# Reordered work at the stage changes of a LoRA MLP and expert-LoRA kernel on one core

## The chip, the core and the metric

One core of a Trainium2 chip. TensorE (PE) multiplies into PSUM banks; ScalarE (ACT) and VectorE (DVE) compute; GpSimd (POOL) and SyncE (SP) mainly issue DMAs here. Every engine runs its own instructions in the order written and waits on semaphores. The metric is the device time of one execution in microseconds, lower is better.

## The reference, cut to what matters

```python
def lora_add(base, inp, A, B):            # one adapter of 16 per sequence
    t = einsum('bri,bni->bnr', A[lora_indices], inp)
    return base + einsum('bor,bnr->bno', B[lora_indices], t) * 0.5
gate = lora_add(x @ W_gate.T, x, A_gate, B_gate)      # 2048 x 1024 -> 2752
up   = lora_add(x @ W_up.T,   x, A_up,   B_up)
act  = silu(gate) * up
x1   = x + lora_add(act @ W_down.T, act, A_down, B_down)
logits = x1 @ Wr.T + 5 * one_hot(language)            # 8 experts
gates  = softmax over the top 2 of logits, 0 elsewhere
h = einsum('btd,erd->bter', x1, A)
out = x1 + x1 @ W.T + 2 * einsum('bter,bte,eor->bto', h, gates, B)
```

x is 8 sequences of 256 tokens by 1024, all in fp32.

## The kernel before

The tokens are worked through in two halves of 1024 (two chunks of 512). Each half goes through three stages: GATE (gate and up, 22 pairs of 128-row weight tiles), DOWN (12 pairs) and OUT (5 pairs). In GATE and OUT, pair 0 holds the rank projections (A of the adapters, or of the experts with the router).

A pair is a two-by-two block product, done with seven block products instead of eight (Strassen-Winograd): products 1, 2, 5, 6, 7, 4, 3, written `(pair, product)` in the code and pair.product here, as 0.6. Products 1, 6, 7 and 4 add up one after the other in bank a; after 1, 6 and 7 the running sum has to be copied out of the bank (`keep` on ACT, tiles `xb<-chain`) before the next product of the same pair may add to it. Product 2 has bank c, 5 bank b, 3 bank d. Each operand is an fp32 block (`xr` for tokens, `stage` for weights) or a sum of blocks. It is split into two rounded parts: ACT writes the high part (`xv_hi`, `wv_hi`), DVE subtracts it to get the low part (`xv_lo`, `wv_lo`), and PE runs three matmuls of 128x128 by 128x512 (high-high, low-high, high-low) for each of four k tiles. A product of GATE or OUT is thus 12 matmuls; one of the last third of DOWN has 9.

The order is written out by hand in `schedule` (line 50) and `down_schedule` (line 88): lists of products (`P`), of rank terms (`L`, one matmul into the bank of an output quarter 11, 22, 21, 12) and of special steps. All engines walk the same lists. For each product in the list, ACT runs `keep` (of products 1, 6, 7), then `ahead`, which rounds the weight block four products further on (a ring of four, `WRING`), and then extra work hung on that step. DVE does likewise: `take_v` (at product 6, adds bank b to the kept sum), `ahead` (low part of the weight block four products on, then the sums of weight blocks for later products), then extras.

At the start of GATE and OUT the token operands also have to be made once per half. The table `PREPARE` (line 225) says behind which step operands 6, 7, 4 and 3 are made: DVE sums blocks of `xr` (`x_sum`), ACT rounds (`round_xs`), DVE subtracts (`split_xs`). The order of the first products is 0.1 0.2 1.1 1.2 0.5 1.5 0.6 1.6 0.7 1.7 0.4 1.4 0.3 in GATE and 0.1 1.1 0.5 1.5 0.2 1.2 0.6 1.6 0.7 1.7 0.4 in OUT. Operand 4 is made behind 1.5 in GATE and behind 1.2 in OUT; in both the next step on ACT is the copy of 0.6's bank.

Pair 0's results in GATE are ranks: `take_c` (line 1487) and `take_d` (line 1504) add banks c and d to kept sums into `xr`, ACT masks them per sequence (`mask_ranks`, line 1158, eight copies of 32x256 behind 0.3), rounds them (`round_ranks`, behind 2.1), DVE splits them (`split_ranks`, behind 1.3). `load_lb`, `round_lb` and `split_lb` bring B of the adapters into `lbw`, one buffer. The first rank terms, of pair 1, need both; they stand behind 2.6.

`bank_a` (line 432) is one of two PSUM banks by the parity of the pair, in all stages. In DOWN the rank part is gathered in `ldown`, scaled, rounded (`round_ldown`) and split (`split_ldown`, line 1627) for the up terms `B`, the first of which stands behind 8.7.

SP issues the loads (`load`, `load_x`, `load_ranks`), POOL the small constant loads, the gather of B and the stores.

Of the kernel before, what the change touches and what calls it, by code (L numbers as in the profile page):

```python
# [6 lines left out]
D = 1024  # L7
F = 2752
KT = D // P
# [215 lines left out]
PREPARE = ({(0, 2): 6, (1, 2): 7, (1, 5): 4, (1, 6): 3}, {}, {(1, 1): 6, (1, 5): 7, (1, 2): 4, (1, 6): 3})  # L225
# [73 lines left out]
def cond_resid_kernel(nc, x_t, w_gu, w_down, a_gu, b_gu, a_down, b_down, w_out, a_exp, b_exp, w_route,  # L299
                      adapter_of, language_of, identity, seq_scale, expert_no, out):  # L300
    with ExitStack() as ctx:
# [130 lines left out]
        def bank_a(p):  # L432
            return chain_b[:, p % 2, :]
# [9 lines left out]
        def bank_of(st, p, j):  # L443
            if st == DOWN and j in (5, 3):
                return bank_d if p % 2 else bc[:, 0, :]
            return {2: bank_c(p), 5: bank_b(p), 3: bank_d}.get(j, bank_a(p))
# [4 lines left out]
        stage_in = [sem(f"stage_in{i}") for i in range(RING)]  # L451
        rank_in = sem("rank_in")
# [107 lines left out]
        def _(pool):  # L560
# [39 lines left out]

            pool.dma_start(scale_of[:, :], seq_scale).then_inc(const_in, 16)
# [50 lines left out]
        def _(sp):  # L652
# [55 lines left out]
            load(0, 0, w_gu[GU - 1])  # L708
            for k in range(KT):
                load_x(0, 0, k)  # L710
# [101 lines left out]
        def _(pe):  # L812
# [3 lines left out]
            def bank_free(half, st, p, j):  # L816

                g = pair_no(half, st, p)
                if st == OUT and (p, j) in ((0, 1), (1, 1), (0, 5), (1, 5), (0, 2), (1, 2), (0, 3)):
                    end = PAIRS[DOWN] - 2  # L820
                    pe.wait_ge(evicted, evicted_no(half, *{(0, 1): (end, 4), (1, 1): (end + 1, 4), (0, 5): (end, 3),
                                                          (1, 5): ("L", LAST_GROUP), (0, 2): (end, 2),
                                                          (1, 2): (end + 1, 2), (0, 3): (end + 1, 3)}[p, j]))
                if j == 1 and (p >= 2 or (st == GATE and half)):
                    pe.wait_ge(a_read, g - 1 if p != 0 else g)
# [90 lines left out]
            def rank_term(half, p, which):  # L916
# [8 lines left out]
                bank = {11: bank_c(p), 22: bank_b(p), 21: bank_a(p), 12: bank_d}[which]  # L925
# [3 lines left out]
            def expert_term(half, q, which):  # L929
# [5 lines left out]
                bank = {11: bank_c(q), 22: bank_b(q), 21: bank_a(q), 12: bank_d}[which]  # L935
# [76 lines left out]
        def _(sc):  # L1012
# [3 lines left out]
            def round_w(half, st, p, j):  # L1016
# [5 lines left out]
                if j in (1, 2, 4):  # L1022
# [92 lines left out]
            def keep(half, st, p, j):  # L1115
# [33 lines left out]
                copy(buf(s, f, c), bank_a(p)).then_inc({1: p1_read, 6: u2_read, 7: u3_read}[j], 1)  # L1149
# [8 lines left out]
            def mask_ranks(half):  # L1158

                g = pair_no(half, GATE, 0)  # L1160
                sc.wait_ge(v_ready, v_before(half, GATE) + VS)
                for c in range(CHUNKS):
                    sc.wait_ge(b_read if c else a_read, g + 1)
                    for side in range(2):
                        rows = slice(64 * c + 32 * side, 64 * c + 32 * side + 32)
                        for b in range(2):
                            cols = slice(b * SEQ, (b + 1) * SEQ)
                            last = copy(xr[0:32, c, side * CH + b * SEQ:side * CH + (b + 1) * SEQ],
                                        buf(0, 1, c)[rows, cols], scale=scale_of[rows, b:b + 1])
                    last.then_inc(rank_masked, 1)  # L1170

            def round_ranks(half):
                if half:
                    sc.wait_ge(lora_done, lora_no(half - 1, OUT, PAIRS[OUT] - 1, 12))
                for c in range(CHUNKS):
                    sc.wait_ge(rank_masked, CHUNKS * half + c + 1)
                    copy(ranks[0:32, 2 * c:2 * c + 2, :], xr[0:32, c, :].rearrange("p (g n) -> p g n", g=2)
                         ).then_inc(rank_rounded, 1)
# [51 lines left out]
            for half in range(HALVES):  # L1230
                if half == 0:
                    sc.wait_ge(const_in, 16 * 5)

                for kind, p, j in ORDER[GATE]:
                    g = pair_no(half, GATE, p)
                    if kind == "P":
                        if j in (1, 6, 7):
                            keep(half, GATE, p, j)
                        if (p, j) == (0, 4):
# [3 lines left out]
                            copy(buf(0, 1, 0), bank_a(0)).then_inc(a_read, 1)  # L1243
# [24 lines left out]
                    elif j == 12:  # L1268
                        mask_ranks(half)

                for kind, p, j in ORDER[DOWN]:
                    if kind == "P":
                        at = STEP[DOWN][(p, j)]
                        ahead(half, BEFORE[DOWN] + at)
# [5 lines left out]
                        if at == 5:  # L1280
                            round_ldown(half)
# [11 lines left out]
                for kind, p, j in ORDER[OUT]:  # L1293
# [37 lines left out]
                    elif kind == "L" and j == 21:  # L1331
                        output_complete(sc, half, OUT, p, 21)
                        if p == 0:
                            sc.wait_ge(v_ready, v_before(half, OUT) + VS)
                            copy(lt[0:EXPERTS, 0:CH], bank_a(0)[0:EXPERTS]).then_inc(a_read, 1)
                        elif (half, p) != LAST_PAIR:
                            if p >= 3:
                                sc.wait_ge(out_stored[p % 2][1][0], out_stores(half, p - 2))
                            copy(buf(p % 2, 1, 0), bank_a(p)).then_inc(a_read, 1)
# [6 lines left out]
        def _(dve):  # L1346
# [122 lines left out]
            def add_x1(half, p, which):  # L1469
# [6 lines left out]
                if which == (1, 0):  # L1476
                    dve.wait_ge(out_stored[p % 2][1][0], out_stores(half, p - 2))
                    output_complete(dve, half, OUT, p, 21)
                    add(x, x1, bank_a(p)).then_inc(a_read, 1)
# [6 lines left out]
            def take_c(half, st, p, dst=None):  # L1486
# [3 lines left out]
                dve.wait_ge(p1_read, g + 1)  # L1490
                add(x00 if dst is None else dst, x00, bank_c(p)).then_inc(c_read, 1)
# [11 lines left out]
            def take_d(half, st, p, dst=None):  # L1503
# [3 lines left out]
                dve.wait_ge(v_read, g + 1)  # L1507
                add(x01 if dst is None else dst, x01, bank_d).then_inc(d_read, 1)

            def act0(half, p):  # L1510
# [3 lines left out]
                times(x00, x00, bank_a(p)).then_inc(a_read, 1)  # L1514
# [7 lines left out]
            def split_ranks(half):  # L1522
                for c in range(CHUNKS):
                    both = xr[0:32, c, :].rearrange("p (g n) -> p g n", g=2)
                    dve.wait_ge(rank_rounded, CHUNKS * half + c + 1)
# [185 lines left out]
            for half in range(HALVES):  # L1711
                for kind, p, j in ORDER[GATE]:
                    if kind == "P":
                        if j == 6:
                            take_v(half, GATE, p)
                            if 2 < p < PAIRS[GATE] - 1 and p % 2:
                                make_t(half, (p - 3) // 2, 6)
                        if half or (p, j) != first[0]:
# [30 lines left out]
                    elif j == 12:  # L1749
                        take_d(half, GATE, p, xr[:, 6, CH:NT] if p == 0 else None)  # L1750
# [4 lines left out]
                for kind, p, j in ORDER[DOWN]:  # L1755
                    if kind == "P":
                        at = STEP[DOWN][(p, j)]
                        if not with_up(p, j):
                            evict(half, p, j)
                        ahead(half, BEFORE[DOWN] + at)  # L1760
# [21 lines left out]
                        if at == 6:  # L1782
                            split_ldown(half)
# [127 lines left out]
```

## Time and profile before

| | us |
|---|---|
| median of three runs (lowest, highest) | 1628.57 (1628.4, 1629.15) |
| the profiled execution | 1628.41 |
| its span, first to last instruction | 1626.8 |

| engine | busy us | share of the span | instructions |
|---|---|---|---|
| PE | 1587.8 | 98% | 6904 |
| DVE | 1168.9 | 72% | 1810 |
| ACT | 667.6 | 41% | 1096 |
| POOL | 144.4 | 9% | 234 |

The mean granted TensorE clock is 0.992 of full. PE is busy in nearly every slice of the span, so the places where it stops are few and each can be looked up in the order of time.

### The profile page before, as it was taken

What the parts mean: (1) busy time and instruction counts of PE and PEld (TensorE: products, weight loads), DVE (VectorE), ACT (ScalarE), POOL (GpSimd) and SP (SyncE); (2) the same over time, 40 slices, a digit from 0 to 9 for tenths busy, and PEclk for the clock granted to TensorE, in tenths of its full rate; (3) what the DMA queues carried; (4) which work ended last, traced back from release to release, by engine and by line L of the source; (5) the groups of instructions that cost most, each with busy time, mean ns of one, the idle gap of its engine ahead of it and who ended that gap; (6) DMA issues with size and microseconds to landing.
All of it is one profiled execution on the core that took longest, in us unless ns stands there. A gap on an engine that the chain in (4) does not pass through costs nothing. (4 is left out here: it accounts for less than half of the span.)

```text
span 1626.8 us, 19934 instructions
## 1 busy us (share of the span) xinstructions
PE 1587.8 (98%) x6904; PEld 1300.8 (80%) x6904; DVE 1168.9 (72%) x1810; ACT 667.6 (41%) x1096; POOL 144.4 (9%) x234
## 2 busy tenths in 40 slices
PE   6999999999999999989999999999999999999899
PEld 5788888888878888778877888888888788878787
DVE  7776666666687868787596666666666979687964
ACT  5543333333352424344355433333334525243532
POOL 4011000000010000000200000000000100000010
PEclk9999999999999999999999999999999999999999
DMA  5235333333365534224632343333335645333243
GB/s 198 68 128 213 111 107 114 107 107 108 133 214 201 185 93 154 92 91 154 143 84 80 111 175 107 107 107 107 107 107 181 246 158 186 85 119 126 97 105 71
DMA packets 99782, 211.01 MB, mean 130 GB/s; under 512 B 9794, under 2 KB 42818, under 8 KB 99682
## 3 DMA queue, kind: packets, MB, share of 16 engines
q1 hardware_dynamic: 79104, 147.48, 27.0%
q0 software_dynamic: 20576, 62.25, 12.3%
q8 instruction: 56, 0.92, 0.2%
q14 instruction: 44, 0.36, 0.1%
q10 hardware_dynamic: 2, 0.00, 0.0%
HBM read 152.54 MB, written 60.03 MB: 131 GB/s over the span
## 5 line engine op out<-in xcount | busy, mean ns | idle before, releaser
L912 PE MATMUL chain<-xv_hi,wv_hi 128*128 128x512 f32 x864 | 344.1, 398 | 28.6 <-ACT xb L1014 16.0
L1348 DVE TENSOR_TENSOR wv_lo<-stage,wv_hi 128x512 fp32r<-128x512 f32 (+1 forms) x312 | 210.4, 676 | 200.5 <-ACT wv_hi L1014 199.7
L912 PE MATMUL chain<-xv_lo,wv_hi 128*128 128x512 f32 x864 | 341.6, 395 | 0.0
L912 PE MATMUL chain<-xv_hi,wv_lo 128*128 128x512 f32 x864 | 341.4, 395 | 0.0
L1014 ACT ACTIVATE wv_hi<-stage 128x512 fp32r<-128x512 f32 (+1 forms) x312 | 192.5, 618 | 332.5 <-PE cd L912 100.4
L1348 DVE TENSOR_TENSOR wv_lo<-sums,wv_hi 128x512 fp32r<-128x512 f32 (+1 forms) x234 | 158.4, 677 | 152.4 <-ACT wv_hi L1014 152.3
L1014 ACT ACTIVATE wv_hi<-sums 128x512 fp32r<-128x512 f32 (+1 forms) x234 | 144.1, 618 | 237.6 <-PE chain L864 94.1
L912 PEld LDWEIGHTS chain<-xv_hi,wv_hi 128*128 128x128 f32 x864 | 165.4, 191 | 68.2 <-ACT xb L1014 19.1
L1014 ACT ACTIVATE xb<-chain 128x512 f32<-128x512 f32 x171 | 101.8, 595 | 236.9 <-PE chain L912 134.7
L912 PEld LDWEIGHTS chain<-xv_hi,wv_lo 128*128 128x128 f32 x864 | 165.3, 191 | 35.4
L912 PEld LDWEIGHTS chain<-xv_lo,wv_hi 128*128 128x128 f32 x864 | 165.8, 192 | 34.6
L864 PE MATMUL chain<-xv_hi,wv_hi 128*128 128x512 f32 x352 | 138.3, 393 | 1.5 <-DVE xr L1351 1.5
L864 PE MATMUL chain<-xv_lo,wv_hi 128*128 128x512 f32 x352 | 137.2, 390 | 0.0
L864 PE MATMUL chain<-xv_hi,wv_lo 128*128 128x512 f32 x352 | 137.1, 389 | 0.0
L912 PE MATMUL cd<-xv_hi,wv_hi 128*128 128x512 f32 x320 | 125.3, 391 | 1.1 <-DVE xr L1351 1.1
L912 PE MATMUL cd<-xv_lo,wv_hi 128*128 128x512 f32 x320 | 124.8, 390 | 0.0
L912 PE MATMUL cd<-xv_hi,wv_lo 128*128 128x512 f32 x320 | 124.7, 390 | 0.0
L912 PE MATMUL bc<-xv_hi,wv_hi 128*128 128x512 f32 x304 | 119.0, 392 | 0.0
L912 PE MATMUL bc<-xv_lo,wv_hi 128*128 128x512 f32 x304 | 118.6, 390 | 0.0
L912 PE MATMUL bc<-xv_hi,wv_lo 128*128 128x512 f32 x304 | 118.5, 390 | 0.0
L1348 DVE TENSOR_TENSOR xv_lo<-xv_lo,xv_hi 128x1024 fp32r<-128x1024 f32 (+1 forms) x70 | 92.8, 1325 | 0.0
L584 POOL DMA_DIRECT2D act_dram<-xb x62 | 33.6, 542 | 638.5 <-DVE xb L1357 612.6
(151 smaller groups left out, 2500.6 us busy)
## 6 DMA issues: line engine op xcount, KB each, us to landing
stage<-w_gu SPq DMA_DIRECT2D x86, 512.0 KB, 4.4
xv_lo<-act_dram SPq DMA_DIRECT2D x28, 1024.0 KB, 5.6
act_dram<-xr POOLq DMA_DIRECT2D x92, 256.0 KB, 2.9
stage<-w_down SPq DMA_DIRECT2D x16, 1024.0 KB, 6.6
act_dram<-xb POOLq DMA_DIRECT2D x62, 256.0 KB, 2.3
xv_lo<-act_dram SPq DMA_DIRECT2D x14, 768.0 KB, 4.5
xb<-lb_dram SPq DMA_DIRECT2D x132, 64.0 KB, 4.5
xr<-x_t SPq DMA_DIRECT2D x32, 256.0 KB, 6.0
```

Of the source, the lines that this page charges most:

```text
L584: pool.dma_start(act_dram[half, i, REGION[j]], variant(j, i)).then_inc(stored[j], 16)
L864: mm = nc.tensor.matmul(bank_of(DOWN, p, j), wv[w][:, n % WRING, k * P:(k + 1) * P], x_operand(j, a, k), start=opens and k == 0 and (w, a) ...
L912: mm = nc.tensor.matmul(out_bank, wv[w][:, n % WRING, k * P:(k + 1) * P], x_operand(j, a, k), start=opens and first, stop=last, skip_group ...
L1014: return nc.scalar.activation(dst, src, ACT.Copy, **kw)
L1348: return nc.vector.tensor_tensor(dst, whole, high.bitcast(F32), ALU.subtract)
```

## The change

- GATE order: the rank terms of pair 1 stand ahead of 2.6 instead of behind it; 2.7 moves behind 3.1; 2.4 moves behind 3.2, and pair 2's terms around it. At the end of GATE all terms of the last pair stand behind 21.3 instead of the first three ahead of it.
- `PREPARE`: operand 4 is made behind 0.6 (so behind the copy of its bank, and on DVE behind `take_v` and `ahead` of 0.6), in GATE and in OUT.
- `bank_a`: in OUT the two banks change places. The waits of OUT's first two products on DOWN's last evictions change places with them, and GATE's first product of the second half waits for one bank a reader less.
- `mask_ranks` is cut in two halves of four copies, behind 0.4 and 1.4; `round_ranks` goes behind 0.3, `split_ranks` and pair 1's `round_lb` behind 2.1, its `split_lb` behind 1.3 (before: behind 2.2); `take_d` of pair 0 comes ahead of `ahead` of 0.3. The wait for the constants moves from ACT's start to `mask_ranks`.
- DOWN: `round_ldown` and `split_ldown` run at 9.6, ahead of that step's `ahead` (before: behind it at 9.6, and behind `ahead` of 8.2).
- Opening: the first weight tile is loaded in two halves, the second behind four token blocks. POOL's five constant loads wait for the last of the first eight token blocks.

```diff
-        at += products((1, 4), (0, 3)) + terms(0, 12) + products((2, 1), (1, 3), (2, 2), (2, 5), (2, 6))
-        at += terms(1, 11, 22, 21, 12) + products((2, 7), (3, 1)) + [("TAIL", 2, 0)] + products((2, 4), (3, 2))
-        at += terms(2, 11, 22, 21) + products((2, 3)) + terms(2, 12)
+        at += products((1, 4), (0, 3)) + terms(0, 12) + products((2, 1), (1, 3), (2, 2), (2, 5))
+        at += terms(1, 11, 22, 21, 12) + products((2, 6), (3, 1), (2, 7)) + [("TAIL", 2, 0)] + products((3, 2))
+        at += terms(2, 11, 22) + products((2, 4)) + terms(2, 21) + products((2, 3)) + terms(2, 12)
...
-        at += terms(p, 21) + products((q, 7), (p, 3)) + terms(p, 12) + products((q, 4)) + terms(q, 11, 22, 21)
-        return at + products((q, 3)) + terms(q, 12)
+        at += terms(p, 21) + products((q, 7), (p, 3)) + terms(p, 12) + products((q, 4), (q, 3))
+        return at + terms(q, 11, 22, 21, 12)
...
-PREPARE = ({(0, 2): 6, (1, 2): 7, (1, 5): 4, (1, 6): 3}, {}, {(1, 1): 6, (1, 5): 7, (1, 2): 4, (1, 6): 3})
+PREPARE = ({(0, 2): 6, (1, 2): 7, (0, 6): 4, (1, 6): 3}, {}, {(1, 1): 6, (1, 5): 7, (0, 6): 4, (1, 6): 3})
...
-        def bank_a(p):
-            return chain_b[:, p % 2, :]
+        def bank_a(st, p):
+            return chain_b[:, (p + (st == OUT)) % 2, :]
...
+            pool.wait_ge(x_in[0][KT - 1], 16)
             pool.dma_start(scale_of[:, :], seq_scale).then_inc(const_in, 16)
...
-            load(0, 0, w_gu[GU - 1])
-            for k in range(KT):
+            sp.dma_start(raw(0, 0, 0), w_gu[GU - 1, :, 0:CH]).then_inc(opening_in, 16)
+            for k in range(KH):
+                load_x(0, 0, k)
+            sp.dma_start(raw(0, 0, 1), w_gu[GU - 1, :, CH:D]).then_inc(stage_in[0], 16)
+            for k in range(KH, KT):
                 load_x(0, 0, k)
...
                 if j == 1 and (p >= 2 or (st == GATE and half)):
-                    pe.wait_ge(a_read, g - 1 if p != 0 else g)
+                    pe.wait_ge(a_read, g - 1)
...
+                        if (p, j) in ((0, 4), (1, 4)):
+                            mask_ranks(half, 1 - p)
+                        if (p, j) == (0, 3):
+                            round_ranks(half)
                         if (p, j) == (2, 1):
-                            round_ranks(half)
-                        if (p, j) == (1, 3):
                             round_lb(half, 0)
...
                         at = STEP[DOWN][(p, j)]
+                        if at == BEGIN_LAST + 5:
+                            round_ldown(half)
                         ahead(half, BEFORE[DOWN] + at)
...
+                        if (p, j) == (0, 3):
+                            take_d(half, GATE, p, xr[:, 6, CH:NT])
                         if half or (p, j) != first[0]:
                             ahead(half, STEP[GATE][(p, j)])
...
+                        if (p, j) == (2, 1):
+                            split_ranks(half)
                         if (p, j) == (1, 3):
-                            split_ranks(half)
-                        if (p, j) == (2, 2):
                             split_lb(half, 0)
-                        elif (p, j) == (2, 7):
+                        elif (p, j) == (2, 6):
                             act1(half, 1)
                             make_t(half, 0, 5)
...
+                        if at == BEGIN_LAST + 5:
+                            split_ldown(half)
                         ahead(half, BEFORE[DOWN] + at)
```

## Rows read from the trace of the kernel before

**Rows 1.** The page: engines; costliest matmul group (busy, mean ns); the chain, a stretch in OUT.

```profile
PE 1587.8 (98%) x6904; PEld 1300.8 (80%) x6904; DVE 1168.9 (72%) x1810; ACT 667.6 (41%) x1096; POOL 144.4 (9%) x234
...
L912 PE MATMUL chain<-xv_hi,wv_hi 128*128 128x512 f32 x864 | 344.1, 398 | 28.6 <-ACT xb L1014 16.0
...
1566.37 2.72 PE cd L912 x12
```

**Rows 2.** Timeline of PE, its stops: start us, us, what, [idle before it <- what ended it].

```profile
463.86 0.50 PE L926 MATMUL cd<-ranks,lbw 96*128 96x512 f32 x1 [0.92 <-DVE lbw L1348]
489.84 0.50 PE L864 MATMUL chain<-xv_hi,wv_hi 128*128 128x512 f32 x1 [0.27 <-DVE xr L1351]
661.41 0.50 PE L897 MATMUL chain<-ranks,xv_hi 96*128 96x512 f32 x1 [1.36 <-DVE ranks L1348]
731.95 0.80 PE L912 MATMUL chain<-xv_hi,wv_hi 128*128 128x512 f32 x1 [4.26 <-ACT xb L1014]
821.64 0.50 PE L912 MATMUL chain<-xv_hi,wv_hi 128*128 128x512 f32 x1 [0.69 <-ACT xb L1014]
846.31 0.50 PE L912 MATMUL chain<-xv_hi,wv_hi 128*128 128x512 f32 x1 [2.62 <-ACT xb L1014]
865.06 0.50 PE L912 MATMUL cd<-xv_hi,wv_hi 128*128 128x512 f32 x1 [0.53 <-DVE xr L1351]
880.90 0.50 PE L912 MATMUL chain<-xv_hi,wv_hi 128*128 128x512 f32 x1 [0.97 <-DVE xb L1357]
```

**Rows 3.** Windows: A:B length, busy us of PE (instructions), PEld, DVE, ACT, POOL, PEclk, DMA.

```profile
41.98:55.83 13.85, 13.85 (x48) 11.18 (x49) 10.47 (x15) 6.71 (x11) 0.00 (x0) 0.78 0.44 152
731.95:745.60 13.65, 13.65 (x48) 11.03 (x49) 11.07 (x17) 6.70 (x11) 0.00 (x0) 0.79 0.67 217
846.31:858.92 12.61, 12.61 (x48) 10.27 (x49) 10.38 (x15) 6.72 (x11) 0.00 (x0) 0.86 0.48 167
100.00:120.00 20.00, 20.00 (x89) 16.49 (x89) 14.97 (x23) 9.02 (x16) 1.62 (x3) 1.00 0.34 115
```

**Rows 4.** Timeline of ACT, then of DVE, at the start of OUT, first half.

```profile
725.44 1.14 ACT L1014 ACTIVATE wv_hi<-stage 128x512 fp32r<-128x512 f32 x2
731.32 0.58 ACT L1014 ACTIVATE xb<-chain 128x512 f32<-128x512 f32 x1
733.31 2.00 ACT L1014 ACTIVATE xv_hi<-xr 128x1024 fp32r<-128x1024 f32 x2
...
726.76 1.29 DVE L1348 TENSOR_TENSOR wv_lo<-stage,wv_hi 128x512 fp32r<-128x512 f32 x2
727.97 2.35 DVE L1354 TENSOR_TENSOR xr<-xr 128x1024 f32<-128x1024 f32 x2
732.65 0.68 DVE L1351 TENSOR_TENSOR xb<-xb,bc 128x512 f32<-128x512 f32 x1
...
733.85 0.69 DVE L1354 TENSOR_TENSOR sums<-stage,sums 128x512 f32<-128x512 f32 x1
```

**Rows 5.** Timeline of DVE at the last third of DOWN, first half.

```profile
655.31 0.69 DVE L1351 TENSOR_TENSOR xr<-xr,chain 128x512 f32<-128x512 f32 x1
659.10 0.42 DVE L1629 CAST ranks<-xb 32x512 fp32r<-32x512 f32 x1
```

**Rows 6.** Timeline of DVE around the first rank terms, second half.

```profile
870.35 0.69 DVE L1526 CAST ranks<-xr 32x1024 fp32r<-32x1024 f32 x1
872.99 1.21 DVE L1348 TENSOR_TENSOR ranks<-xr,ranks 32x1024 fp32r<-32x1024 f32 x1
878.71 0.68 DVE L1351 TENSOR_TENSOR xb<-xb,cd 128x512 f32<-128x512 f32 x1
880.15 0.69 DVE L1357 TENSOR_TENSOR xb<-xb,chain 128x512 f32<-128x512 f32 x1 [0.17 <-ACT xb L1260]
```

**Rows 7.** The opening: timeline of ACT, then of DVE.

```profile
15.28 1.34 ACT L1014 ACTIVATE stage<-xb 128x256 f32<-128x256 f32 x4 [0.25 <-DMA xb<-a_gu]
...
16.65 0.69 DVE L1351 TENSOR_TENSOR sums<-stage 128x512 f32<-128x512 f32 x1 [0.81 <-ACT stage L1014]
```

More of the change, by code:

```diff
@@ L451, in cond_resid_kernel @@
         stage_in = [sem(f"stage_in{i}") for i in range(RING)]
+        opening_in = sem("opening_in")
         rank_in = sem("rank_in")
@@ L820, in bank_free @@
                     end = PAIRS[DOWN] - 2
-                    pe.wait_ge(evicted, evicted_no(half, *{(0, 1): (end, 4), (1, 1): (end + 1, 4), (0, 5): (end, 3),
+                    pe.wait_ge(evicted, evicted_no(half, *{(0, 1): (end + 1, 4), (1, 1): (end, 4), (0, 5): (end, 3),
                                                           (1, 5): ("L", LAST_GROUP), (0, 2): (end, 2),
@@ L924, in rank_term @@
                     pe.wait_ge(v_read, pair_no(half, GATE, p) + 1)
-                bank = {11: bank_c(p), 22: bank_b(p), 21: bank_a(p), 12: bank_d}[which]
+                bank = {11: bank_c(p), 22: bank_b(p), 21: bank_a(GATE, p), 12: bank_d}[which]
                 nc.tensor.matmul(bank, lbw[0:96, f * 2 * P + c * P:f * 2 * P + (c + 1) * P], ranks[0:96, 2 * c + f, :],
@@ L934, in expert_term @@
                     pe.wait_ge(v_read, pair_no(half, OUT, q) + 1)
-                bank = {11: bank_c(q), 22: bank_b(q), 21: bank_a(q), 12: bank_d}[which]
+                bank = {11: bank_c(q), 22: bank_b(q), 21: bank_a(OUT, q), 12: bank_d}[which]
                 for w, a in PASSES:
@@ L1021, in round_w @@
                     sc.wait_ge(product_done, n - WRING + 1)
-                if j in (1, 2, 4):
+                if n == 0:
+                    sc.wait_ge(opening_in, 16)
+                    src = raw(half, 0, 0)
+                elif j in (1, 2, 4):
                     tile_arrived(sc, half, f2 if j == 4 and st != DOWN else f1)
@@ L1148, in keep @@
                         sc.wait_ge({(0, 0): c_read, (0, 1): d_read, (1, 1): b_read}[f, c], pair_no(half, OUT, 0) + 1)
-                copy(buf(s, f, c), bank_a(p)).then_inc({1: p1_read, 6: u2_read, 7: u3_read}[j], 1)
+                copy(buf(s, f, c), bank_a(st, p)).then_inc({1: p1_read, 6: u2_read, 7: u3_read}[j], 1)
             def act_tail(half):
@@ L1156, in act_tail, with mask_ranks @@
                     copy(xr[0:TAIL, 4, cols], xr[TAIL:2 * TAIL, 6, cols]).then_inc(tail_silu, 1)
[L1158 to L1170, printed above, removed]
+            def mask_ranks(half, c):
+                if half == 0:
+                    sc.wait_ge(const_in, 16 * 5)
+                sc.wait_ge(t_ready, t_before(half, GATE) + TS)
+                sc.wait_ge(v_ready, v_before(half, GATE) + V_PIECES[GATE][7] + 2)
+                sc.wait_ge(b_read if c else a_read, pair_no(half, GATE, 0) + 1)
+                for side in range(2):
+                    rows = slice(64 * c + 32 * side, 64 * c + 32 * side + 32)
+                    for b in range(2):
+                        cols = slice(b * SEQ, (b + 1) * SEQ)
+                        last = copy(xr[0:32, 1 - c, side * CH + b * SEQ:side * CH + (b + 1) * SEQ],
+                                    buf(0, 1, c)[rows, cols], scale=scale_of[rows, b:b + 1])
+                last.then_inc(rank_masked, 1)
             def round_ranks(half):
@@ L1174, in round_ranks @@
                     sc.wait_ge(lora_done, lora_no(half - 1, OUT, PAIRS[OUT] - 1, 12))
-                for c in range(CHUNKS):
-                    sc.wait_ge(rank_masked, CHUNKS * half + c + 1)
-                    copy(ranks[0:32, 2 * c:2 * c + 2, :], xr[0:32, c, :].rearrange("p (g n) -> p g n", g=2)
+                for n in range(CHUNKS):
+                    c = 1 - n
+                    sc.wait_ge(rank_masked, CHUNKS * half + n + 1)
+                    copy(ranks[0:32, 2 * c:2 * c + 2, :], xr[0:32, n, :].rearrange("p (g n) -> p g n", g=2)
                          ).then_inc(rank_rounded, 1)
@@ L1230, in _ @@
             for half in range(HALVES):
-                if half == 0:
-                    sc.wait_ge(const_in, 16 * 5)
                 for kind, p, j in ORDER[GATE]:
@@ L1242, in _ @@
                                 sc.wait_ge(out_stored[0][1][0], out_stores(half - 1, 4))
-                            copy(buf(0, 1, 0), bank_a(0)).then_inc(a_read, 1)
+                            copy(buf(0, 1, 0), bank_a(GATE, 0)).then_inc(a_read, 1)
                         if half or (p, j) != first[0]:
@@ L1279, in _ @@
                         at -= BEGIN_LAST
-                        if at == 5:
-                            round_ldown(half)
                         if at == 7:
@@ L1334, in _ @@
                             sc.wait_ge(v_ready, v_before(half, OUT) + VS)
-                            copy(lt[0:EXPERTS, 0:CH], bank_a(0)[0:EXPERTS]).then_inc(a_read, 1)
+                            copy(lt[0:EXPERTS, 0:CH], bank_a(OUT, 0)[0:EXPERTS]).then_inc(a_read, 1)
                         elif (half, p) != LAST_PAIR:
@@ L1338, in _ @@
                                 sc.wait_ge(out_stored[p % 2][1][0], out_stores(half, p - 2))
-                            copy(buf(p % 2, 1, 0), bank_a(p)).then_inc(a_read, 1)
+                            copy(buf(p % 2, 1, 0), bank_a(OUT, p)).then_inc(a_read, 1)
                         if p == PAIRS[OUT] - 1 and half + 1 < HALVES:
@@ L1478, in add_x1 @@
                     output_complete(dve, half, OUT, p, 21)
-                    add(x, x1, bank_a(p)).then_inc(a_read, 1)
+                    add(x, x1, bank_a(OUT, p)).then_inc(a_read, 1)
                     return
@@ L1490, in take_c @@
                 dve.wait_ge(p1_read, g + 1)
+                if p == 0:
+                    dve.wait_ge(v_ready, v_before(half, st) + V_PIECES[st][4] + 2)
                 add(x00 if dst is None else dst, x00, bank_c(p)).then_inc(c_read, 1)
@@ L1507, in take_d @@
                 dve.wait_ge(v_read, g + 1)
+                if p == 0:
+                    dve.wait_ge(v_ready, v_before(half, st) + VS)
                 add(x01 if dst is None else dst, x01, bank_d).then_inc(d_read, 1)
@@ L1513, in act0 @@
                 dve.wait_ge(silu0_done, (PAIRS[GATE] - 1) * half + p)
-                times(x00, x00, bank_a(p)).then_inc(a_read, 1)
+                times(x00, x00, bank_a(GATE, p)).then_inc(a_read, 1)
             def act1(half, p):
@@ L1522, in split_ranks @@
             def split_ranks(half):
-                for c in range(CHUNKS):
-                    both = xr[0:32, c, :].rearrange("p (g n) -> p g n", g=2)
-                    dve.wait_ge(rank_rounded, CHUNKS * half + c + 1)
+                for n in range(CHUNKS):
+                    c = 1 - n
+                    both = xr[0:32, n, :].rearrange("p (g n) -> p g n", g=2)
+                    dve.wait_ge(rank_rounded, CHUNKS * half + n + 1)
                     nc.vector.tensor_copy(ranks[64:96, 2 * c:2 * c + 2, :], both)
@@ L1748, in _ @@
                         act0(half, p)
-                    elif j == 12:
-                        take_d(half, GATE, p, xr[:, 6, CH:NT] if p == 0 else None)
+                    elif j == 12 and p:
+                        take_d(half, GATE, p)
                         if p == PAIRS[GATE] - 2:
@@ L1781, in _ @@
                             scale_ldown(half)
-                        if at == 6:
-                            split_ldown(half)
                         if at in (17, 18, 19, 20):
```

4 lines of the change are left out of this document (1 added, 3 removed).

## The prediction, made before the changed kernel was run

> **What bounds the kernel now.** I read the page's engine table first: PE is busy for 98% of the span, DVE for 72% [rows 1]. PE is the bound, and a change of order can only win where PE stops. So the second view is PE's timeline, in which I looked for rows that have idle time before them; the reader is to see how few they are and what ended each [rows 2]. The second half repeats the first: the stops of DOWN and OUT that are shown from the first half stand in the second half too, 803 us later, at nearly the same lengths; of GATE's start the second half is shown. There are four long stops, one per half at the start of GATE and of OUT, each ahead of product 0.7 and each ended by an ACT copy out of bank a (4.26 and 2.62 us are shown). Short ones: 1.36 ahead of the first up term in DOWN, 0.92 ahead of the last pair's first rank term and 0.27 a little later, 0.97 ahead of 3.1, 0.53 ahead of 1.3 (these in both halves), and 0.69 once, where the second half begins.
>
> The third view is windows over the four products 0.7, 1.7, 0.4, 1.4 that follow a long stop. A product of 12 matmuls takes 2.72 us at the full clock [rows 1], so four take 10.88. They take 13.85, 13.65 and 12.61, at a mean granted clock of 0.78, 0.79 and 0.86, against 1.00 in an undisturbed window [rows 3]: after a stop PE runs for a while at 1.2 instead of 2.4 GHz. A long stop is paid twice: 2.97, 2.77 and 1.73 us on top of the idle time.
>
> A stop's idle time is also understated a little: a matmul is drawn 0.398 us long [rows 1] while one follows the other every 2.72/12 = 0.23, so a stop that goes altogether gives its idle time plus 0.17.
>
> **The change, part by part.**
>
> *Operand 4 behind the copy of 0.6* (four places). Before, in OUT: DVE finishes two weight blocks at 726.76 to 727.97, then sums operand 4 from 727.97; ACT has rounded its weight blocks at 726.58 and then sits behind operand 4, so the copy of 0.6 starts at 731.32 and PE's 0.7 at 731.95, 0.63 later [rows 2, 4]. After: ACT copies 0.6 at once, about 726.6, so 0.7 follows 1.6 with no stop, at about 727.7. On DVE, three instructions now stand ahead of operand 4 that stood behind it: the first at 732.65, the third at 733.85, 0.60 apart, together 1.80 [rows 4]. The copy of 1.6 takes the old place of 0.6's: 731.32 + 1.80 = 733.12, and PE's 1.7 starts at 733.75. 0.7 ends at 727.69 + 2.72 = 730.41. So the stop is not gone: it moves from 0.7 to 1.7 and is 4.26 - 2.72 + 1.80 = 3.34 long, 0.92 shorter; in GATE of the second half 2.62 becomes 1.70. Behind it, one new small wait: the copy of 0.7 on ACT comes after a copy and a rounding (1.0, half of 731.32 to 733.31) and operand 3 (2.00), so 0.4 can start 1.0 + 2.0 + 0.63 = 3.63 after the copy of 1.6 starts, while PE is there 0.63 + 2.72 = 3.35 after it: 0.28 lost [rows 1, 4]. The cover for DVE's three instructions is PE's 0.7; without it they would cost their 1.80.
>
> The clock behind the moved stop: no row has a stop of 3.3 us. The nearest, 2.62, cost 1.73; 4.26 cost 2.77 [rows 2, 3]. I take 1.7, as one product of the four is now ahead of the stop; the ends are nothing and the 2.97 of the dearest window. For the 1.70 stop the ends are nothing (the 0.97 stop) and 1.73; I take half, 0.85. Gains: GATE first half 0.92 + 2.97 - 1.7 - 0.28 = 1.9; each OUT 0.92 + 2.77 - 1.7 - 0.28 = 1.7; GATE second half 0.92 + 1.73 - 0.85 - 0.28 = 1.5. Sum 6.8. With no fall of the clock it is 6.8 + 3 x 1.7 + 0.85 = 12.8; with 2.97 at three places and 1.73 at the fourth it is 6.8 - 3 x 1.27 - 0.88 = 2.1.
>
> The row says that the clock falls after each such stop. The Trainium skill ("TensorE: Matmul & The Clock Gate", Part 1) says that the monitor runs free of the kernel's start, so that one and the same stop can meet it at different moments; the windows agree in that like stops cost 2.97 and 2.77, and a somewhat shorter one 1.73. By that rule each of the three stops of 3.3 could cost far less or more than 1.7; this makes the first two rivals.
>
> *Split of the low-rank part in DOWN.* PE's 1.36 stop ends when DVE has split it; the four instructions run from 659.10 to PE's 661.41, 2.3 us. They now follow the eviction that starts at 655.31, so they end by about 655.31 + 0.60 + 2.31 = 658.2, over 1.5 us before PE needs them at 661.41 - 1.36 = 660.05 [rows 2, 5]. What they push back on DVE is a weight block for a product behind the first up term and operand work needed later still, under cover of three products. 1.36 + 0.17 twice: 3.1.
>
> *Bank a in OUT.* The second half's 0.1 waits 0.69 for the copy of OUT's last result. With the banks changed over it needs the other bank, free long before: 0.69 + 0.17 = 0.9. The price is that OUT's own 0.1 waits for an eviction one product of DOWN later; between it and 0.1 stand two products and their up terms, so I put it at nothing.
>
> *take_d ahead of ahead at 0.3.* The 0.53 stop is bank d waiting for this addition behind other DVE work. It now waits for the same product as the weight block that it overtakes (ACT cannot round that block sooner either), so it costs nothing: 0.53 + 0.17 twice, 1.4.
>
> *Rank terms of pair 1 ahead of 2.6.* 3.1 waits 0.97 for bank a's reader: `take_c` at 878.71, silu, the multiplication at 880.15 [rows 2, 6]. The terms move one product up, but so does what stood between: one product lies between terms and 3.1, before and after. What changes is DVE: `take_v` of pair 2 (0.60, as in rows 4) no longer stands ahead of `take_c`. So the stop shrinks by 0.6 (ends: nothing, and all of 0.97 + 0.17): 1.2 in two halves. The new need: the ranks must be split 2.72 earlier. `split_ranks` takes 870.35 to 874.2, 3.85 us [rows 6]; now behind 2.1, it ends some 9 us after 2.1 starts and the B split some 10.2, while PE gets there after four products, 10.88. It holds with 0.7 to spare.
>
> *Terms behind 21.3.* The 0.92 stop goes, but the stop of 0.27 further on is ended by DVE, which then has the same additions later [rows 2]: what PE wins it waits for there. Ends nothing and 0.92; nearer the first: 0.3, twice 0.6.
>
> *Opening.* PE's first products will start sooner, but the rows that count are ACT's rank copies at 15.28, with only 0.25 of idle time ahead that the load ends, and DVE's first weight sum at 16.65 behind them [rows 7]: I read DVE's list from there to the 0.7 of this half as one chain of work that hangs on that sum. The halves of the first tile are worth nothing beyond that. The small loads leave the first token blocks alone, and fall among the rank loads instead. Ends: 1.3 either way (the length of the rank copies); I take 0.3.
>
> **Sum.** 6.8 + 3.1 + 0.9 + 1.4 + 1.2 + 0.6 + 0.3 = 14.3. The profiled execution took 1628.41 (span 1626.8 and 1.6 around it), 0.16 under the median of 1628.57. 1628.41 - 14.3 = 1614.1, at the median 1614.3.
>
> **The rivals.**
> - *The clock does not fall behind the moved stops.* The gain is 12.8 - 6.8 = 6.0 more: 1608.3. For: the stops are shorter and lie at other moments. Against: 2.62 sufficed [rows 2, 3]. 0.13.
> - *The clock falls as dearly as before*, so that the reorder gives 2.1 instead of 6.8: 1619.0. For: 3.34 is nearer to 4.26 than to 2.62. Against: one product less runs at the lower clock. 0.17.
> - *DVE is the bound at the stage starts*, as its additions only change places: what PE gains ahead of GATE's and OUT's starts is waited for there, and of the list only bank a, `take_d` and half of DOWN's 3.1 remain, 0.9 + 1.4 + 1.6 = 3.9, with 2.1 of the reorder: 1628.6 - 6.0 = 1622.6. For: DVE ends the stop at 489.84 [rows 2]. Against: over the span it is busy for 72% only [rows 1]. 0.06.
> - *Slower: the rank terms stop PE.* Place: the first rank term, both halves; each us by which DVE's splits come later than 10.9 after 2.1 starts is a us lost, and from a stop of 2.6 on the clock adds 1.7. It outweighs 14.3 from 14.3/2 - 1.7 = 5.5 us of stop per half; at 6.5 the time would be 1628.6 - 14.3 + 2 x 8.2 = 1630.7. For: the spare 0.7 is small. Against: DVE's whole split is 3.85. 0.03.
>
> **How the numbers follow.** The forecast has the rest, 0.61. Its own ends, with the small edits' bounds, are about 4 either side. I let the range reach over the first rival and the second: 1608 to 1620.5, which leaves about 0.15 to 0.2 out. 0.2% is 3.3 us, about what a measurement of this kernel can tell from no change. Faster by more: the forecast, the first two rivals and half of the third, 0.94; within: the other half, 0.03; slower: 0.03.
>
> **What would show it.** No stop ahead of 0.7, and one ahead of 1.7 of some 3.3 us (1.7 in GATE of the second half), ended by the ACT copy; a granted clock below 1.00 in the windows behind. No stop at the first up term, at 1.3, and at the second half's 0.1; under 0.6 ahead of 3.1. If 0.7 still waits, or the first rank term of pair 1 does, the forecast's main step is wrong; if the stops are as said and the time is not, it is the clock.

## The result, and the profile after

| | before | after |
|---|---|---|
| median us (lowest, highest) | 1628.49 (1627.45, 1629.15), 4 runs | 1619.76 (1616.8, 1620.78), 4 runs |
| ratio, 95% interval | | 0.9952 [0.994, 0.9963] |
| the profiled execution, its span | 1628.41, 1626.8 | 1620.78, 1619.1 |
| mean granted TensorE clock | 0.992 | 0.996 |

By the medians the change makes the kernel 8.7 us faster, by the ratio 7.8 us (6.0 to 9.8). The forecast was 14.3 us faster, at 1614.3, so the sum was too large by 5.6 us or, by the ratio, by 6.5. The median lies inside the range of 1608 to 1620.5, near its upper end; by the ratio the time is 1620.7, just beyond it.

PE's timeline of the kernel after, its main rows with idle time before them (to be held against [rows 2]; most of the second half's, which repeat the first's, and those of the opening are left out):

```profile
43.99 0.50 PE L917 MATMUL chain<-xv_hi,wv_hi 128*128 128x512 f32 x1 [3.11 <-ACT xb L1019]
485.63 0.50 PE L869 MATMUL chain<-xv_hi,wv_hi 128*128 128x512 f32 x1 [1.19 <-DVE xr L1358]
659.32 0.50 PE L869 MATMUL chain<-xv_hi,wv_hi 128*128 128x512 f32 x1 [0.49 <-DVE xr L1358]
663.77 0.50 PE L869 MATMUL chain<-xv_hi,wv_hi 128*128 128x512 f32 x1 [1.65 <-DVE xr L1358]
730.59 0.50 PE L917 MATMUL chain<-xv_hi,wv_hi 128*128 128x512 f32 x1 [3.20 <-ACT xb L1019]
842.06 0.50 PE L917 MATMUL chain<-xv_hi,wv_hi 128*128 128x512 f32 x1 [1.72 <-ACT xb L1019]
868.42 0.50 PE L917 MATMUL chain<-xv_hi,wv_hi 128*128 128x512 f32 x1 [0.43 <-DVE xb L1364]
1462.31 0.72 PE L869 MATMUL chain<-xv_hi,wv_hi 128*128 128x512 f32 x1 [1.85 <-DVE xr L1358]
```

Nothing waits ahead of 0.7, of the first up term, of 1.3 or of the second half's 0.1. The stops of 3.11, 3.20 and 1.72 stand ahead of 1.7, and 0.43 is left ahead of 3.1. Three rows have no place in the forecast: 0.49 and 1.65 in DOWN (0.49 and 1.85 in the second half), and 1.19 at 485.63, where 0.27 stood.

Windows of the kernel after from the moved stop on (columns as in [rows 3], which they answer):

```profile
43.99:55.83 11.84, 11.84 (x51) 9.60 (x52) 9.54 (x14) 10.09 (x19) 0.00 (x0) 1.00 0.30 101
730.59:744.00 13.41, 13.41 (x57) 10.72 (x57) 10.42 (x15) 7.29 (x12) 0.00 (x0) 0.87 0.57 196
842.06:855.00 12.94, 12.94 (x56) 10.49 (x57) 10.63 (x16) 11.16 (x21) 0.00 (x0) 1.00 0.27 90
```

Behind the moved stops the clock does not fall at the starts of GATE here (1.00), and it falls for a shorter time at OUT's (0.87, where it was 0.79).

To see where time went, I took each product's first matmul in both traces and subtracted the starts. Between two products, the change of that difference is what the step gave. Two profiled executions of the kernel after are set beside the one of before (after 1620.78; after again 1622.09, from the experiments):

| step | forecast | after | after again |
|---|---|---|---|
| opening, to 0.6 of the first half | -0.3 | +0.2 | +0.3 |
| operand 4, four places, with the clock | -6.8 | -9.3 | -5.6 |
| `take_d` and the rank terms of pair 1 | -2.6 | -2.25 | -2.3 |
| terms behind 21.3 | -0.6 | +0.6 | +0.6 |
| DOWN, from 8.7 to 10.1 | -3.1 | +3.9 | +1.5 |
| bank a | -0.9 | -1.0 | -1.0 |
| small stops elsewhere in DOWN | 0 | +0.3 | +0.1 |
| sum | -14.3 | -7.6 | -6.4 |

One step has the wrong sign by a wide margin, DOWN. One has a size that differs by 3.7 us between two executions of one and the same program.

### The profile page after: what moved, and what is told of

Same layout as the page of the kernel before. It is cut to its first block and busy times, and to the rows that moved or that the text cites. A ratio compares the mean times of both kernels' runs of the same rounds, so it can differ in the third digit from the quotient of the medians.

```text
span 1619.1 us, 19938 instructions
## 1 busy us (share of the span) xinstructions
PE 1584.4 (98%) x6904; PEld 1296.9 (80%) x6904; DVE 1168.5 (72%) x1810; ACT 668.0 (41%) x1096; POOL 144.4 (9%) x234
```

## Experiments

Each ratio is to the kernel before on the same chip, with its 95% interval.

### DOWN: the edit alone, and taken back

e10_down_only is the kernel before with the edit of DOWN and nothing else; e1_down_undone is the kernel after with the edit reversed. The cut shows DVE's part; ACT's `round_ldown` moves in the same way.

```diff
+                        if at == BEGIN_LAST + 5:
+                            split_ldown(half)
                         ahead(half, BEFORE[DOWN] + at)
...
-                        if at == 6:
-                            split_ldown(half)
```

> The changed kernel with its DOWN edit alone taken back. Theory (load): in the changed kernel the split that was moved ahead of the weight blocks delays the last block split and block sum of pair 8, which free the ring slots, so the load of pair 10's weights starts late, DVE waits for it, and PE waits for DVE: stops of 0.49 and 1.65 us in place of 1.36, and once a fall of the clock. Taken back: the 1.36 stop returns, the two others go; about 3.9 us less than the changed kernel (1.0 in the first half, 2.9 in the second), near 1615.9. Rival (the DOWN edit gains as predicted, and the time was lost elsewhere): 3.1 us more, near 1622.9.

> The kernel before with the DOWN edit alone (round_ldown and split_ldown at 9.6, ahead of that step's work for later products). Theory (the split pushes back the block sums that free a ring slot, so that a weight load comes later and DVE waits for it): the 1.36 stop goes, two others of 0.5 and 1.65 come a few products later; 0.5 to 1.5 us per half lost, 1 to 3 slower than before, up to 3 more with a fall of the clock. The prediction's own step: 3.1 faster. Rival (in the changed kernel the load is late only because the half comes earlier): nothing lost, 3.1 faster.

e1: 1617.3 us, 0.9942 [0.9929, 0.9956]; the stretch from 8.7 to 10.1 takes as long as before in both halves, with the 1.36 stop back. Its time alone does not show the gain, as its interval overlaps that of the kernel after (0.9952 [0.994, 0.9963]). e10: 1628.05 us, 1.0006 [0.9997, 1.0015]. The 3.1 us are not there. In its trace the stretch is 0.70 and 0.82 longer than before, 1.5 in all, with two new stops. The timeline of e10, of PE, then SP's loads, then DVE:

```profile
662.52 0.50 PE L864 MATMUL chain<-xv_hi,wv_hi 128*128 128x512 f32 x1 [0.51 <-DVE xr L1351]
666.59 0.50 PE L864 MATMUL chain<-xv_hi,wv_hi 128*128 128x512 f32 x1 [1.27 <-DVE xr L1351]
...
660.58 2.15 SPq L705 DMA_DIRECT2D stage<-w_down  x2
...
656.58 0.68 DVE L1348 TENSOR_TENSOR ranks<-xb,ranks 32x512 fp32r<-32x512 f32 x1
659.90 0.55 DVE L1354 TENSOR_TENSOR sums<-stage,sums 128x384 f32<-128x384 f32 x1
665.38 0.56 DVE L1351 TENSOR_TENSOR sums<-stage 128x384 f32<-128x384 f32 x1 [2.44 <-DMA stage<-w_down]
```

And the same places in the kernel before, SP, then DVE:

```profile
659.19 3.69 SPq L705 DMA_DIRECT2D stage<-w_down  x2
...
658.52 0.55 DVE L1354 TENSOR_TENSOR sums<-stage,sums 128x384 f32<-128x384 f32 x1
665.05 0.56 DVE L1351 TENSOR_TENSOR sums<-stage 128x384 f32<-128x384 f32 x1
```

The reader is to see one chain. The block sum at 658.52 is the last reader of a weight buffer: SP issues the next `w_down` load as it ends (659.07, 659.19). Before, the split of the low-rank part came right behind that sum, at 659.10 [rows 5]. In e10 it comes ahead, the sum ends at 660.45 and the load is issued at 660.58. In the kernel before, the first of the two loads landed 4.4 us behind its issue, at 663.6, some 1.4 us ahead of its use at 665.05; in e10 it takes 4.8 us from 660.58, and DVE is there first. The wait for data at 665.38, 2.44 long, is new: DVE works in order, so evictions stand behind it, and PE waits for a bank. The same 2.3 us of splitting, moved ahead of one sum, delay a load.

The interval of e10, from 0.5 us less to 2.4 us more, leaves out a gain of 3.1 and holds a loss of 1.5, but by itself it does not show a loss. Runs of a like clock can be compared. With a mean granted clock of 0.993, e10 took 1628.7 to 1631.0 us and the kernel before, in its 33 runs beside these experiments, 1627.0 to 1628.4; with 0.995 and 0.996, 1625.8 to 1628.05, against 1624.5 to 1626.7 with 0.995. At the like clock it is over 1 us slower.

### DOWN: is it the load?

e4_short_load is the kernel after with the loads of pairs 10 and 11 cut to one of six row tiles; those pairs compute on old data.

```diff
-                sp.dma_start(down_raw(half, p), w_down[2 * i:2 * (i + n), ...
+                part = 1 if p in (10, 11) else 2 * n
+                sp.dma_start(down_raw(half, p)[:, 0:part, :], w_down[2 * i:2 * i + part, ...
```

> The changed kernel, where the weight loads of DOWN's pairs 10 and 11 bring one of their six row tiles only (the rest keeps old values). Theory (load): DVE no longer waits for the load, the 1.65 stop goes, the 0.49 stop stays: 1.7 us less per half and no fall of the clock, near 1615.5. Rival (the low-rank split on DVE itself, standing ahead of the evictions, makes both stops): both stay, near 1619.8.

1616.15 us, 0.9939 [0.9924, 0.9954]. The timeline of e4, PE's only stop there, then DVE's wait and SP's issue:

```profile
660.30 0.50 PE L871 MATMUL chain<-xv_hi,wv_hi 128*128 128x512 f32 x1 [0.49 <-DVE xr L1360]
...
661.34 0.56 DVE L1360 TENSOR_TENSOR sums<-stage 128x384 f32<-128x384 f32 x1 [0.63 <-DMA stage<-w_down]
...
658.34 2.10 SPq L708 DMA_DIRECT2D stage<-w_down  x2
```

The load is still issued late, but it is short, and the stop of 1.65 is gone. The 0.49 stays: this one is DVE's own queue, with the split ahead of an eviction. With the short load the stretch from 8.7 to 10.1 is 0.84 and 0.85 shorter than before, where it was 1.06 and 2.83 longer in after and 0.77 and 0.73 longer after again. So the failed step has two parts, and the larger one is the load; without it the edit would have given 1.7 of the 3.1. That shorter loads also leave the DMA engines to other traffic is not separated here.

### DOWN: other places for the split

e12_down_between puts `split_ldown` behind `ahead` of 9.6 in the kernel after. e2_down_v_later is e1 with the third part of DOWN's operand 4, 1.75 us of DVE, put behind the split.

```diff
-            {1: (47,), 2: (49,), 5: (51,), 6: (53,), 3: (55,), 7: (57,), 4: (60,)})
+            {1: (47,), 2: (49,), 5: (51,), 6: (53,), 3: (55,), 7: (57,), 4: (62,)})
```

> The changed kernel with split_ldown behind DVE's work for later products at 9.6, not ahead of it (the rounding stays ahead). Load theory: if the block sum that frees the slot of pair 10's load is the one at 9.6, it is no longer held back by the 2.3 us of the split; the stops of 0.49 and 1.65 shrink or go, and the split still ends before PE's first up term; 1 to 1.5 us per half, 1616 to 1617.5. Rival (DVE has no 2.3 us to spare anywhere in these products): the stops stay, or stand at the up term instead, and the time is that of the changed kernel, 1619.

> As e1, but operand 4's third (the last piece of the last third's operands, 1.67 us on DVE) is made two steps later, behind the low-rank split instead of ahead of it; the weight block splits keep their place. Theory (load): slots are freed as early as before or earlier, the low-rank split ends about 1.7 us sooner, at PE's arrival: no stop ahead of the first up term and none behind it; 1.5 us less per half than e1, near 1613. Rival (DVE's own amount of work bounds this stretch): the stop moves on to a later eviction, near e1's 1616.

e12: 1621.87 us, 0.9962 [0.9949, 0.9976], no better than after (0.995 [0.9937, 0.9964] on the same chip). The timeline of e12, PE, DVE and SP:

```profile
658.15 0.50 PE L902 MATMUL chain<-ranks,xv_hi 96*128 96x512 f32 x1 [1.03 <-DVE ranks L1355]
665.49 0.50 PE L869 MATMUL chain<-xv_hi,wv_hi 128*128 128x512 f32 x1 [1.47 <-DVE xr L1358]
...
658.61 0.55 DVE L1361 TENSOR_TENSOR sums<-stage,sums 128x384 f32<-128x384 f32 x1
...
659.26 2.32 SPq L707 DMA_DIRECT2D stage<-w_down  x2
```

My guess for e12, that the sum which frees the buffer is the one of 9.6, was wrong: it belongs to the step of 8.2 (658.61), the load follows its end by 0.1 as in the other kernels, and the split is still ahead of it. PE stops in both places. e2: 1615.9 us, 0.9936 [0.9923, 0.995], against 1617.3 for e1; these times overlap, and what follows is read from the trace. What had to move was the operand, which PE needs later, and not the split past the sum. The up term no longer waits, a stop of 0.53 comes behind it (661.29), and the stretch is 0.65 shorter than before in each half, not the 1.5 that was expected.

### Operand 4: alone, and one product later

e3_prepare_only is the kernel before with the edit of `PREPARE` and the two waits that it needs. e9_prepare_16 is the kernel after with operand 4 one product later still, and operand 3 behind it:

```diff
-PREPARE = ({(0, 2): 6, (1, 2): 7, (0, 6): 4, (1, 6): 3}, {}, {(1, 1): 6, (1, 5): 7, (0, 6): 4, (1, 6): 3})
+PREPARE = ({(0, 2): 6, (1, 2): 7, (1, 6): 4, (0, 7): 3}, {}, {(1, 1): 6, (1, 5): 7, (1, 6): 4, (0, 7): 3})
```

> The kernel before with the new place of operand 4 alone. Theory: the four long stops move from 0.7 to 1.7 and shrink by 0.9 each, and the clock falls for a shorter time: 3.3 + 1.8 + 2.4 + 1.6 = 9 us less than before (differences of the two traces at these places), near 1619.4. Rival (DVE is the bound at the stage starts and the gain is given back): under 4 us, 1625 or more.

> The changed kernel with operand 4 one more copy later, behind 1.6, and operand 3 behind 0.7. Theory (each product put ahead of operand 4 gives PE 2.72 us of cover and costs DVE two or three instructions, 1.2 to 1.8): no stop ahead of 1.7; one ahead of 0.4, about 1.6 us, none in GATE of the second half; the clock falls less or not at all. 1.6 at four places and 1.7 at three: 6 to 11 us less, 1609 to 1614. Rival (operand 4 itself becomes the bound, so the stop only moves on, and operand 3 is late too): within 2 us of the changed kernel.

> The changed kernel once more, beside the next three. If the scatter of its four runs (1616.8 to 1620.8) is one of how often and how long TensorE's clock falls, it comes out between 1616 and 1621 again, ratio 0.993 to 0.996, and the stops ahead of 1.7, of the rank terms and in DOWN stand where they stood, while the stretches of a lower clock lie elsewhere. If the scatter is something else, the stops themselves differ.

e3: 1620.58 us, 0.9964 [0.9951, 0.9978], that is 5.9 us [3.6, 8.0], where the prediction had 6.8 and I expected 9. e9: 1610.82 us, 0.9903 [0.9888, 0.9918]. After again: 1619.9 us, 0.995 [0.9937, 0.9964]. The timelines of e9, PE, then ACT at the start of OUT:

```profile
44.95 0.50 PE L917 MATMUL chain<-xv_hi,wv_hi 128*128 128x512 f32 x1 [1.67 <-ACT xb L1019]
65.21 0.50 PE L931 MATMUL cd<-ranks,lbw 96*128 96x512 f32 x1 [0.75 <-DVE lbw L1355]
730.79 0.50 PE L917 MATMUL chain<-xv_hi,wv_hi 128*128 128x512 f32 x1 [1.68 <-ACT xb L1019]
839.60 0.50 PE L917 MATMUL chain<-xv_hi,wv_hi 128*128 128x512 f32 x1 [0.48 <-ACT xb L1019]
859.56 0.50 PE L931 MATMUL cd<-ranks,lbw 96*128 96x512 f32 x1 [0.40 <-DVE lbw L1355]
...
728.12 2.13 ACT L1019 ACTIVATE xv_hi<-xr 128x1024 fp32r<-128x1024 f32 x2 [3.44 <-DVE xr L1361]
730.16 0.58 ACT L1019 ACTIVATE xb<-chain 128x512 f32<-128x512 f32 x1
```

The stop moves on to 0.4 and is 1.5 us shorter than in the kernel after: the same shift again, since ACT's wait for operand 4 (3.44) now has two products of PE beside it. The price is a wait at the first rank term, 0.75 in the first half and 0.40 in the second. In its trace the four places give 5.1, 4.9, 3.5 and 4.5 us, 18.0 in all against 9.3 in after. Of the difference, 5.7 us are idle time (1.44 + 1.52 + 1.24 + 1.52); the other 3.0 lie at OUT's starts, where the clock fell in after and did not in e9.

One of the four places has a limit that the kernel after hides. In e1, e2, e5 and e6 (the last two stand further on), 0.7 of the first half's GATE still waits 1.3 us for the copy of 0.6. The timeline of e1, PE, then the window from 0.6 to 0.7 in after and in e1 (columns as in [rows 3]):

```profile
37.38 0.47 PE L917 MATMUL chain<-xv_hi,wv_hi 128*128 128x512 f32 x1 [1.33 <-ACT xb L1019]
...
30.75:37.93 7.18, 7.17 (x24) 5.71 (x25) 7.18 (x9) 4.16 (x6) 6.89 (x5) 0.76 0.00 0
...
30.35:37.38 7.03, 5.71 (x24) 4.42 (x25) 7.03 (x9) 4.09 (x6) 6.74 (x5) 1.00 0.04 10
```

The two products take 7.0 to 7.2 us in all nine traces with operand 4 in this place, and 5.44 in the second half. In after, after again, e3, e4 and e12 the clock falls behind the opening's stop ahead of 0.6 (0.76 in this window of after), and PE comes too late to wait; in the other four it does not fall there, and PE waits. DVE is busy throughout.

For the clock, take one stop of equal length, ahead of 1.7 in OUT of the first half: 3.20 in after, 3.23 after again, 3.22 in e12. Windows of equal length behind it, after again and e12 (that of after is above):

```profile
731.83:745.24 13.41, 13.41 (x47) 10.80 (x48) 10.51 (x15) 6.72 (x11) 0.00 (x0) 0.78 0.62 204
...
732.28:745.69 13.41, 13.41 (x63) 10.65 (x64) 11.57 (x18) 8.58 (x14) 0.00 (x0) 1.00 0.60 200
```

The granted clock is 0.78, 0.87 and 1.00, in 13.41 us PE starts 47, 57 and 63 of the matmuls, and the place gains 0.72, 1.92 and 3.35 us. So one stop of 3.2 us costs about 0, 1.4 or 2.6 us on top (3.35 less what was gained) through time at 1.2 instead of 2.4 GHz, and which it is changes from run to run. Over all profiled executions here the stops of 3.1 to 3.2 us were followed by a fall in 21 of 27 cases. The 18 of 1.65 to 1.72 at the stage starts were followed by none, the 2.62 stop by one in the kernel before and by none in e10. e9 and its two relatives below have a mean clock of 0.999 in all 12 runs and spread over 0.8 to 2.3 us; the kernel before ran at 0.992 to 0.995 and spread over 1624.5 to 1629.2.

### The end of GATE, and the opening

e5_end_terms_undone takes back the order of the last terms of GATE; e6_small_later lets POOL's constant loads wait for the last token block of the second chunk, not of the first.

```diff
-        at += terms(p, 21) + products((q, 7), (p, 3)) + terms(p, 12) + products((q, 4), (q, 3))
-        return at + terms(q, 11, 22, 21, 12)
+        at += terms(p, 21) + products((q, 7), (p, 3)) + terms(p, 12) + products((q, 4)) + terms(q, 11, 22, 21)
+        return at + products((q, 3)) + terms(q, 12)
```
```diff
-            pool.wait_ge(x_in[0][KT - 1], 16)
+            pool.wait_ge(x_in[1][KT - 1], 16)
```

> The changed kernel with the last pair's rank terms ahead of 21.3 again. Theory (DVE bounds the passage from GATE to DOWN): the 0.92 stop returns and the stop at DOWN's 0.7 falls from 1.19 to 0.3; within 0.6 us of the changed kernel, rather faster. Rival (the move gains its 0.92 and the loss behind it has another cause): 1.8 us slower.

> The changed kernel, with the five small loads held back until the last token block of the second chunk has landed. Theory: in the changed kernel they share the DMA engines with the second chunk's token blocks, for which DVE waits 0.23 and 1.09 us, and this eats the 1.3 us that the rank copies win. Held back: those waits go, the first half's 0.6 starts 1.3 us sooner, 1.3 us less in all (1618.5). Rival (the token blocks are late because of their own number and order): no difference.

e5: 1618.53 us, 0.9944 [0.9931, 0.9958], which the times do not tell from after; in the trace the stretch from GATE to DOWN is as long as before, 0.3 and 0.25 shorter than in after. Its PE timeline, and the window there in the kernel after (columns as in [rows 3]):

```profile
459.68 0.50 PE L931 MATMUL cd<-ranks,lbw 96*128 96x512 f32 x1 [0.93 <-DVE lbw L1355]
485.64 0.50 PE L869 MATMUL chain<-xv_hi,wv_hi 128*128 128x512 f32 x1 [0.22 <-DVE xr L1358]
...
455.00:490.00 35.00, 33.60 (x146) 26.84 (x145) 33.41 (x48) 17.97 (x25) 4.09 (x8) 1.00 0.63 224
```

DVE is busy for 33.41 of 35.00 us, so PE waits for it in one place or the other: 0.93 and 0.22 here, 0.21 and 1.19 in after. e6: 1618.76 us, 0.9953 [0.994, 0.9967], no difference from after. Its rows do not confirm that the small loads hold back the token blocks: DVE still waits 1.06 for one (0.23 and 1.09 in after), and the start of 0.6 lies between 0.4 earlier and 0.7 later than before over all these traces, with no order by kernel. The opening is worth nothing that can be measured here.

### Together

e8_all is after with the edits of e2, e6 and e9; e11_all_end adds that of e5.

> The changed kernel with the DOWN edit of e2, the small loads of e6 and the operands of e9 together. If the three theories hold and the places are independent, the gains add up: 1619.8 - 6.9 - 1.3 - 8 = about 1603.5 (1601 to 1608). If one stage's gain is given back in the next, 1610 or more.

> The best kernel so far (e8_all: operand 4 behind 1.6, DOWN edit taken back with operand 4's third later, small loads later) with the terms at the end of GATE as before. From the stretch from GATE to DOWN in e5, 0.25 to 0.3 per half: 1606.7, 0.5 under e8_all's 1607.2; if the two do not add, the same within 0.3.

e8: 1607.22 us, 0.9878 [0.9863, 0.9893]. e11: 1607.38 us, 0.9876 [0.9861, 0.9892]. Both beat the kernel before by 20 us and the kernel after by 12. e8 is some 3.7 us above what I expected: of the edits e2's adds in full (-0.65 per half in the trace), e6's gives nothing. Between e8 and e11 the traces show 0.25 and 0.15 in the two halves, which the times cannot tell apart.

## Why the prediction was right or wrong, step by step

- **Where PE stops, and how stops move: right at three of the four places.** Forecast for 1.7 were 3.34 and 1.70; 3.11, 3.20 and 1.72 were found. The 0.28 at 0.4 did not come. In the first half's GATE the copy of 0.6 still bounds 0.7, with a stop of 1.3 wherever the clock had not fallen ahead of it; the prediction had no stop there.
- **The split in DOWN: the step that failed, 4.6 us of it.** "What they push back on DVE is a weight block for a product behind the first up term and operand work needed later still, under cover of three products." The prediction looked at who needs the result of the delayed work and not at who waits for its input buffer. The same block sum lets SP load two pairs further on, a load has some 5 us to landing there, and three products of cover don't hold a load that has only just enough time. Forecast -3.1; e10's trace and after again show +1.5, and e4 names the load. In the profiled execution of after the second half's stop of 1.85 was followed by a fall of the clock too, and the step came to +3.9.
- **Terms behind 21.3: wrong by 1.2 us.** The rule used was right (PE waits for DVE's same additions later), but the value was taken inside "ends nothing and 0.92", and it came out at a loss, below the lower end. With DVE busy for 95% of this stretch, a reorder can cost as well.
- **The clock: a size that is no constant.** The prediction took 2.97, 2.77 and 1.73 from single windows of one execution as what these stops cost, and 1.7 for the moved ones. e10, whose stops in GATE and OUT are those of before, gains 4.7 us at the four places against that execution through the clock alone: in the profiled execution, on which the sum rests, the kernel before was on the dear side (0.992, where its runs lie between 0.992 and 0.995). The reorder by itself gives 5.9 by e3's time, with 6.8 inside its interval, of which the shorter stops themselves are about 4 (1.0 to 1.07 at three places, 0.9 at the fourth). The Trainium skill ("TensorE: Matmul & The Clock Gate", Part 1) says that the monitor runs free of the kernel, so that the number of slow matmuls at a kernel's start changes from run to run; the windows at 0.78, 0.87 and 1.00 behind one and the same stop agree with that. The prediction cited it, and gave the clock two rivals, yet kept one value for each place in the sum.
- **Rank terms and `take_d`: right in kind.** The stop ahead of 3.1 is 0.43, as its 0.97 less 0.6 says. Two matmuls among the moved terms now start 0.11 late each, so 0.55 of the 1.2 came; `take_d` gave 1.7 for 1.4. **Bank a:** 1.0 for 0.9.
- **Opening:** 0.3 forecast, nothing found. ACT's rank copies did come 1.3 earlier (13.98), but DVE then waits for token blocks.

The range reached to 1620.5 for the clock's sake, and what moved the time there was mainly DOWN: that the median lies inside it is luck. The second rival's 1619.0 is near the measured time by number only. Its mechanism, a clock as dear as before, is not what happened: in the two executions the four places gave 9.3 and 5.6, not 2.1.

## What to carry to other kernels

When work is put ahead of other work on an engine, list for each delayed instruction both who reads its result and who waits to overwrite its input: a ring buffer freed late is a load issued late, and it still needs its full time to land. What a stop costs through the clock should enter a sum as a spread taken from several executions; shortening such stops further pays twice, in idle time and in clock (e9). Where two engines are both near full in a stretch, a reorder mostly moves the wait, and it can cost (0.3 us per half at the end of GATE). A stop that is missing from one trace can be hidden by a lower clock ahead of it, so look for it in several.

## What the hardware showed that I had not expected

- The same stop of 3.2 us, in the same program, is followed by a granted clock of 0.78 in one execution and 0.87 in another; kernels without stops over 1.7 us behind the opening ran at 0.999 every time.
- Two `w_down` loads of 768 KB took 4.7 us (median from issue to landing, last third of DOWN in the first half) in the kernel before, where SP was done issuing the second some 3.3 us behind the first, and 5.7 in after and in e10, where it was done 1.8 to 2.1 us behind. No run separates this spacing from other traffic.
